# Fourth graph layer: sender rows built on TensorE without the mask product, picked on VectorE by a product and a sum, with 16-bit sender keys and relative rows

## The chip, the cores and the metric

The kernel runs on one core of a Trainium2 chip. A core has four compute engines used here: TensorE (PE, matrix products, with its weight loads listed apart as PEld), VectorE (DVE), ScalarE (ACT) and GpSimd (POOL). SyncE (SP) issues most of the transfers, GpSimd the indirect ones. Each engine works through its own row of instructions in order, and semaphores tie the rows together. The metric is the device time of one execution, in microseconds; three runs are given, with their median.

## The reference

Four graph layers run one after the other on 3125 nodes with 64 features and 53125 edges (sorted by receiver). Each adds its result to x:

```python
h = relu(layernorm(x)); x = x + L0(h)      # three rounds of degree-normed sums over the edges
h = relu(layernorm(x)); x = x + L1(h)      # weighted graph convolution
h = relu(layernorm(x)); x = x + L2(h)      # mean of the neighbours, two matrices
h = relu(layernorm(x)); x = x + L3(h)
```

The change is in the last one:

```python
def L3(nodes, edges, senders, receivers):
    x = concatenate([nodes[senders], nodes[receivers], edges])   # E x 192
    h = relu(x @ msg_W1 + msg_b1)                                # E x 128
    messages = relu(h @ msg_W2 + msg_b2)                         # E x 64
    agg = segment_sum(messages, receivers)                       # N x 64
    y = relu(concatenate([nodes, agg]) @ node_W1 + node_b1) @ node_W2 + node_b2
    y = (y - mean(y)) * rsqrt(var(y) + 1e-5) * ln_scale + ln_offset
    return nodes + y
```

## The kernel before

The edges are cut into 416 tiles of 128 edges (tile t holds edges 128 t to 128 t + 127). In the fourth layer an iteration `it` takes Q = 4 groups (q = 0 to 3) of G = 4 tiles (j = 0 to 3), and there are 26 iterations. Since the edges are sorted by receiver, the messages of a group fall on at most 42 neighbouring nodes, a window, whose sum is added to `acc_t`; `drel` is an edge's receiver relative to the window's first node.

**Sender rows.** For nearly every tile GpSimd gathers the 128 senders' rows of `table` into `X[:, q, j, 0:64]` by one indirect transfer (L1130). In the groups q = 1, 2 and 3 (`MADE`) the tile j = 2 is not gathered but made by TensorE: 13 gathers and 3 made tiles in an iteration. The nodes lie in 25 chunks of 128. A sender's number is read as low = number mod 512 (its place in a span of four chunks) and high = number div 512 (which of 7 spans). `keys` holds the tile's sender numbers, loaded by SyncE once for every partition (`load_keys`). `senders` on VectorE splits them into `keys_low` and `keys_high` and compares: `hot_low[:, u, m, :]` (m = 0 to 3) has a one where the low part names this partition of chunk m, `hot_high` where the high part names the span. `make_rows` on TensorE then writes `made`, 128 edges by 7 spans by 64 features, in one PSUM bank: first a product of `hot_high` with `others`, which puts -16 under every span but the right one, then eight products of `hot_low` with the two 16-bit halves of the features (`h_parts`), four chunks by two halves. `choose_rows` on VectorE takes the maximum over the seven spans into `X[:, q, 2, 0:64]` and signals `rows_chosen`.

**The rest of a group.** `turn_rows` on TensorE transposes the four tiles of X; ScalarE copies the result from PSUM (`x_t`); `hidden_sums` multiplies with the first weights and adds the receivers' part through `onehot_t`, a one-hot of relative rows that `receivers` on VectorE builds by comparing `drel_bc` (the group's relative rows, loaded for 126 partitions by `edge_loads`) with `row_of`; ScalarE applies the relu; `message_sums`, VectorE's `message`, TensorE's `window_sums` with the one-hots of `plain_hots`, and VectorE's `add_window` follow. The node part of the layer runs along, five iterations late (`NODES_LAG`): `node_hidden` and a product in `make_rows` of q = 1 on TensorE, then five dependent steps on VectorE, `node_norm` (L1818 to L1822), once in an iteration.

**What sets the order.** `steps` writes each engine's row from a list of pairs (lag, function): at step s a function with lag l does group s - l. TensorE's step: make_rows (lag 0), turn_rows (1), node_hidden (0), hidden_sums (2), message_sums (3), window_sums (5). VectorE's step: choose_rows (1), senders (0, for the next group), receivers (1), message (4), plain_hots (2), node_norm (in one step of four), add_window (7). The first five iterations are written out, the others are a loop (`Fori`), so the q = 3 tile of one iteration is chosen at the head of the loop's next turn.

**Ahead of the layer.** At the kernel's start VectorE and ScalarE prepare the edges' columns: `src_lo`, `src_hi`, sort keys and `drel_t`, which SyncE stores to `drel_flat` in two pieces (`drel_stored`). GpSimd waits for these stores before it clears the adjacency's edges (L1152). GpSimd sets up `others` before the fourth layer's gathers. Between the layers SyncE stores `pr_table`, the receivers' products, which `node_loads` reads back a window at a time into `prw`.

Of the kernel before, what the change touches and what calls it, by code (L numbers as in the profile page):

```python
# [5 lines left out]
F32 = mybir.dt.float32  # L6
# [18 lines left out]
G = 4  # L25
# [691 lines left out]
def dense_path(nc, sem, base_row, pair_row, x, src, dst, edge_attr, edge_weight, w1, b1, w2s, w2n, mw1, mb1, mw2, mb2,  # L717
# [3 lines left out]
    with ExitStack() as ctx:  # L721
# [6 lines left out]
        drel_flat = nc.dram_tensor("drel_flat", [T * P], F32, kind="Internal").ap()  # L728
# [18 lines left out]
        drel_t, src_t, dst_t, key_r_t, key_l_t, key_b_t, key_rest = (carve("prep", 4 * P) for _ in range(7))  # L747
        below = carve("prep", 4 * THR)
# [77 lines left out]
        w_res = src_i[:, 0:T].bitcast(F32)  # L826

# [3 lines left out]
        drel_bc = carve("l3", Q * G * P)[0:RP, :].rearrange("p (q e) -> p q e", q=Q)  # L831
# [7 lines left out]
        keys = carve("l3", NM * P).bitcast(I32).rearrange("p (u e) -> p u e", u=NM)  # L839
        keys_low = carve("l3", NM * P).bitcast(I32).rearrange("p (u e) -> p u e", u=NM)  # L840
        keys_high = carve("l3", NM * P).bitcast(I32).rearrange("p (u e) -> p u e", u=NM)
        hot_low = carve("l3", NM * 2 * P).bitcast(F16).rearrange("p (u m e) -> p u m e", u=NM, m=4)
        hot_high = carve("l3", NM * P // 2).bitcast(F16)[0:HIGH, :].rearrange("p (u e) -> p u e", u=NM)
        others = carve("l3", HIGH * D // 2).bitcast(F16)[0:HIGH, :]
# [149 lines left out]
        def on_sync(sp):  # L994
            sp.wait_ge(ev("drel_t_ready"), 1)
            flat_t = drel_t.rearrange("p (c e) -> p c e", e=P)
            sp.dma_start(drel_flat[0:3 * P * P].rearrange("(c p e) -> p c e", p=P, e=P), flat_t[:, 0:3, :]).then_inc(drel_stored, 16)
            sp.dma_start(drel_flat[3 * P * P:T * P].rearrange("(p e) -> p e", e=P), flat_t[0:T - 3 * P, 3, :]).then_inc(drel_stored, 16)
# [59 lines left out]
            sp.wait_ge(drel_stored, 32)  # L1058
# [52 lines left out]
        def on_gpsimd(pool):  # L1111
# [40 lines left out]
            pool.wait_ge(drel_stored, 32)  # L1152
# [29 lines left out]
            with pool.Fori(1, NC) as c:  # L1182
# [5 lines left out]
            pool_link(pool.memset(others, -16.0))  # L1188
            pool.affine_select(out=others.rearrange("p (s f) -> p s f", f=D), in_=others.rearrange("p (s f) -> p s f", f=D),
                               compare_op=ALU.not_equal, fill=0.0, base=0, pattern=[[-1, HIGH], [0, D]],  # L1190
                               channel_multiplier=1).then_inc(ev("chooser_ready"), 1)
# [28 lines left out]
        def on_scalar(act):  # L1220
# [163 lines left out]
        def on_tensor(pe):  # L1384
# [220 lines left out]
            def make_rows(it, q):  # L1605
# [70 lines left out]
            pe.wait_ge(ev("chooser_ready"), 2)  # L1676
# [10 lines left out]
        def on_vector(dve):  # L1687
# [101 lines left out]
            def senders(it, q):  # L1789
# [4 lines left out]
                dve.tensor_scalar(keys_low[:, u, :], keys[:, u, :], SPAN - 1, None, ALU.bitwise_and).then_inc(ev("keys_split"), 1)  # L1794
# [465 lines left out]
```

## Time and profile before

| | us |
|---|---|
| runs | 1186.30, 1184.93, 1185.72 |
| median | 1185.72 |
| the profiled execution's own time | 1185.38 |
| its span (first to last instruction) | 1183.3 |

| engine | busy us | share of the span | instructions |
|---|---|---|---|
| PE | 1041.9 | 88% | 7006 |
| PEld | 720.0 | 61% | 7006 |
| DVE | 857.3 | 72% | 2837 |
| ACT | 391.7 | 33% | 827 |
| POOL | 608.0 | 51% | 769 |

The shares are means over four layers with different limits. The fourth layer runs from about 690 us to about 1160 us, and what the change touches there is read from that stretch: which engine is busy without a gap, which wait ends last, and how long before it is needed a result is there. Times in the rows are counted from the span's start.

### The profile page before, as it was taken

To read this page: it belongs to the slowest core of one execution; us is meant where nothing else is said; L and a number is where in the kernel's file an instruction comes from. 1 tells how busy PE (TensorE), PEld (TensorE's weight loads), DVE (VectorE), ACT (ScalarE), POOL (GpSimd) and SP (SyncE) were. 2 spreads that over 40 slices of the span, in tenths; PEclk is the share of its full clock that TensorE was granted. 3 is DMA by queue.
4 is the path that set the end of the run, shared out by engine and by line. 5 is a ranking of instruction groups with operands and counts; after the bars stand their busy time and mean duration, and the time that the engine had idled before them with its cause. 6 is when DMAs were issued, how large, how long until landed. Compare 5 with 4: busy or idle time off the path is not lost.

```text
span 1183.3 us, 27291 instructions
## 1 busy us (share of the span) xinstructions
PE 1041.9 (88%) x7006; PEld 720.0 (61%) x7006; DVE 857.3 (72%) x2837; ACT 391.7 (33%) x827; POOL 608.0 (51%) x769
## 2 busy tenths in 40 slices
PE   2789886999789988888867969999999999999995
PEld 1466554455357766666653656777777777777773
DVE  7999998745788777777555686666667667667665
ACT  2577776011133222222201343333333333333321
POOL 4454342000055777777700037777767777677750
PEclk9799998999989999999967959999999999999997
DMA  2000002300020111111170066655556555565551
GB/s 62 1 0 0 0 0 92 154 1 1 1 45 18 25 26 26 26 26 26 26 232 15 17 180 138 134 136 135 126 130 136 130 129 133 132 132 130 132 111 28
DMA packets 142551, 88.47 MB, mean 75 GB/s; under 512 B 98717, under 2 KB 120794, under 8 KB 142378
## 3 DMA queue, kind: packets, MB, share of 16 engines
q1 hardware_dynamic: 124168, 70.31, 22.4%
q0 software_dynamic: 16960, 17.40, 8.5%
q8 instruction: 21, 0.34, 0.1%
q10 hardware_dynamic: 1378, 0.22, 0.1%
q14 instruction: 24, 0.20, 0.1%
HBM read 75.51 MB, written 12.35 MB: 74 GB/s over the span
## 4 chain that ended last, share of the span: by engine, by line
PE 64%; POOL 12%; issue 9%; DVE 9%; ACT 3%; DMA 1%; ACTq 1%; DVEq 0%; SPq 0%; POOLq 0%
POOL pair L1130 12%; PE seg L1502 11%; PE seg L1617 9%; PE big L1653 8%; PE seg L1661 7%; PE big L1430 5%; PE seg L1671 5%; PE big L1643 4%; ACT A L1242 2%; PE big L1654 2%; PE seg L1613 2%; PE seg L1543 2%; DVE acc_mem L1902 2%; PE big L1532 1%; PE seg L1441 1%
## 5 line engine op out<-in xcount | busy, mean ns | idle before, releaser
L1130 POOL DMA_INDIRECT A<-table,idx x338 | 330.0, 976 | 137.9 <-issue 122.5
L1130 POOL DMA_INDIRECT pair<-table,idx x192 | 188.8, 983 | 209.7 <-issue 198.4
L1430 PE MATMUL big<-acc_mem 128*128 128x500 f16 x416 | 122.2, 407 | 25.4 <-DVE acc_mem L1902 12.0
L1242 ACT CAST A<-big 128x500 f32 x208 | 125.4, 603 | 46.2 <-PE big L1433 24.2
L1365 ACT COPY A<-big 128x512 f32<-128x512 f32 x104 | 60.8, 584 | 233.5 <-PE big L1643 233.5
L1661 PEld LDWEIGHTS seg<-A 128*128 128x128 f32 x832 | 109.4, 192 | 37.1 <-issue 34.1
L1502 PE MATMUL seg<-A,acc_mem 128*128 128x512 f16 (+1 forms) x525 | 108.1, 362 | 24.4 <-DVEq L2030 16.5
L1298 ACT COPY A<-big 128x500 f32<-128x500 f32 x112 | 64.6, 577 | 187.3 <-PE big L1532 187.3
L1902 DVE TENSOR_SCALAR acc_mem<-iota_r,acc_mem 128x500 f16<-128x500 f16 x416 | 122.2, 355 | 2.5 <-PE big L1433 1.5
L1617 PE MATMUL seg<-A 128*128 128x384 f16 (+1 forms) x624 | 120.4, 336 | 0.0
L1653 PE MATMUL big<-A 128*128 128x512 f32 x208 | 106.7, 594 | 2.5 <-DMA A<-pr_table 2.5
L1532 PE MATMUL big<-A 128*128 128x500 bf16 x448 | 106.5, 381 | 2.0 <-DVE A L1751 0.9
L1543 PE MATMUL seg<-A,cur 128*64 128x160 f32 x700 | 106.4, 303 | 0.0
L1661 PE MATMUL seg<-A 128*128 128x64 f32 x832 | 104.2, 268 | 0.0
L1543 PEld LDWEIGHTS seg<-A,cur 128*64 128x64 f32 x700 | 90.8, 137 | 19.2 <-issue 18.9
L1502 PEld LDWEIGHTS seg<-A,acc_mem 128*128 128x128 f16 x525 | 47.7, 100 | 76.0 <-issue 30.4
L1830 DVE TENSOR_REDUCE A<-seg 128x64 f32<-128x448 f32 x78 | 48.7, 624 | 60.3 <-PE seg L1617 36.8
L1371 ACT ACTIVATE A<-big,A 128x512 f32<-128x512 f32 x104 | 71.5, 687 | 50.2 <-PE big L1654 50.2
L1761 DVE TENSOR_SCALAR A<-iota_r,acc_mem,A 128x500 bf16<-128x500 f16 x224 | 79.0, 414 | 6.4 <-PE big L1532 5.2
L1617 PEld LDWEIGHTS seg<-A 128*128 128x128 f16 x624 | 55.0, 98 | 46.9 <-issue 17.0
L1799 DVE TENSOR_SCALAR A<-A 128x128 f16<-128x128 int32 x312 | 72.7, 302 | 8.7
L1532 PEld LDWEIGHTS big<-A 128*128 128x128 f16 x448 | 60.1, 147 | 29.4 <-DVE A L1751 2.0
(255 smaller groups left out, 1574.6 us busy)
## 6 DMA issues: line engine op xcount, KB each, us to landing
A<-drel_flat SPq DMA_DIRECT2D x104, 252.0 KB
A<-in_edge_attr_dram SPq DMA_DIRECT2D x103, 128.0 KB
spilled_adjacency<-A SPq DMA_DIRECT2D x1, 7074.0 KB, 18.3
A<-spilled_adjacency SPq DMA_DIRECT2D x6, 1152.0 KB, 11.7
A<-table,idx POOLq DMA_INDIRECT x338
A<-in_src_dram SPq DMA_DIRECT2D x78, 64.0 KB
A<-pr_table SPq DMA_DIRECT2D x104, 31.5 KB
pair<-table,idx POOLq DMA_INDIRECT x192
```

The source lines that it names most:

```text
L1130: pool.indirect_dma_start(out=rows[:, q, j, 0:D], out_offset=None, in_=table, in_offset=bass.IndirectOffsetOnAxis(ap=idx[:, q, j:j + 1], a ...
L1242: nc.scalar.copy(A[:, :, bass.ds(bases[k], PW)], big[:, k % 4, 0:PC].rearrange("p (s d) -> p s d", d=PW)).then_inc(window_kept, 1)
L1430: nc.tensor.matmul(big[:, k % 4, 0:PC], hot_l[:, h, :, (2 * k + j) % 8], hot_r[:, 2 * (k % 4) + j, :], start=(j == 0), stop=(j == 1))
L1502: op = nc.tensor.matmul(seg[:, 2 + k % 2, 0:cols], parts[:, s, :, :], A[:, s, 4 * k * P:4 * k * P + cols], start=(s == 0), stop=(s == NC - 1))
L1532: op = nc.tensor.matmul(big[:, k % 4, 0:PC], hot_l1[:, h, m, :, (2 * k + j) % 8], hot_r1[:, 2 * (k % 4) + j, :], start=(j == 0 and m == 0) ...
L1543: op = nc.tensor.matmul(seg[0:D, 2 + buf, 0:SC], cur[:, s, :], stage1[:, buf, s, :], start=(s == 0), stop=(s == NC - 1))
L1617: op = nc.tensor.matmul(made[:, 0:held.shape[2] * D], hot_low[:, u, m, :], held[:, k, :, :], start=False, stop=(m == 0 and k == 1))
L1653: nc.tensor.matmul(big[:, 2 + r, :], mw1_se, x_t[:, r, :], start=True, stop=False)
L1661: op = nc.tensor.matmul(seg[:, 2 + r, j * D:(j + 1) * D], hid_t[:, r, j * P:(j + 1) * P], mw2_sb, start=True, stop=True)
L1761: op = dve.tensor_scalar(hot_r1[:, 2 * (k % 4) + j, :], iota_r[:, :], key_r[:, bass.ds(t, 1)], scale1[:, bass.ds(t, 1)], ALU.is_equal, ALU ...
L1799: dve.tensor_scalar(hot_low[:, u, m, :], keys_low[:, u, :], iota_4[:, m:m + 1], 1.0 / SCALE, ALU.is_equal, ALU.mult)
L1902: op = dve.tensor_scalar(hot_r[:, 2 * (k % 4) + j, :], iota_r[:, :], key_r[:, bass.ds(it * (2 * PS) + 2 * k + j, 1)], None, ALU.is_equal)
```

## The change

What it does:

- The product of `hot_high` with `others` is gone from `make_rows`; with it `others`, `hot_high`, `keys_high`, `keys_low` and their instructions. The eight products that are left run over m = 0 to 3, the first one starting the accumulation.
- `choose_rows` compares the numbers 0 to 6 with the edge's span number (`src_high`, one column of a tile) into `chunk_of` (128 by 7), multiplies `made` with it, broadcast over the 64 features, into `picked` in SBUF (128 by 448), and sums `picked` over the spans. Each of the three waits for the one before.
- The sender numbers' low parts are computed once at the start (`src_low`), cast to 16 bits by ScalarE (`low_16`) and stored in DRAM (`low_flat`); `keys` is loaded from there. `drel_flat` and `drel_bc` become 16-bit as well. SyncE makes four stores instead of two, and `drel_stored` is waited for at 64 instead of 32.
- `src_high` is written after the second layer's features are split, by two instructions of VectorE.

```diff
-        drel_flat = nc.dram_tensor("drel_flat", [T * P], F32, kind="Internal").ap()
+        drel_flat = nc.dram_tensor("drel_flat", [T * P], F16, kind="Internal").ap()
+        low_flat = nc.dram_tensor("low_flat", [T * P], F16, kind="Internal").ap()
...
         def on_sync(sp):
-            sp.wait_ge(ev("drel_t_ready"), 1)
...
+            for ready, rows, flat in (("drel_16_ready", drel_16, drel_flat), ("low_16_ready", low_16, low_flat)):
+                sp.wait_ge(ev(ready), 1)
+                rows = rows.rearrange("p (c e) -> p c e", e=P)
+                sp.dma_start(flat[0:3 * P * P].rearrange("(c p e) -> p c e", p=P, e=P), rows[:, 0:3, :]).then_inc(drel_stored, 16)
+                sp.dma_start(flat[3 * P * P:T * P].rearrange("(p e) -> p e", e=P), rows[0:T - 3 * P, 3, :]).then_inc(drel_stored, 16)
...
-                sp.dma_start(keys[:, u, :], src[bass.ds(tile * P, P)].partition_broadcast(P)).then_inc(keys_loaded[u], 16)
+                sp.dma_start(keys[:, u, :], low_flat[bass.ds(tile * P, P)].partition_broadcast(P)).then_inc(keys_loaded[u], 16)
...
         def on_gpsimd(pool):
-            pool.wait_ge(drel_stored, 32)
+            pool.wait_ge(drel_stored, 64)
             pool.memset(A[:, :, 0:PW], 0.0)
             pool.memset(A[:, :, N - PW:AW], 0.0).then_inc(ev("edges_cleared"), 1)
...
-            pool_link(pool.memset(others, -16.0))
-            pool.affine_select(out=others.rearrange("p (s f) -> p s f", f=D), in_=others.rearrange("p (s f) -> p s f", f=D),
...
         def on_scalar(act):
+            act.wait_ge(ev("drel_t_ready"), 1)
+            nc.scalar.copy(drel_16, drel_t).then_inc(ev("drel_16_ready"), 1)
...
+            act.wait_ge(ev("src_low_ready"), 1)
+            nc.scalar.copy(low_16, src_low).then_inc(ev("low_16_ready"), 1)
...
             def make_rows(it, q):
-                nc.tensor.matmul(made, hot_high[:, u, :], others, start=True, stop=False)
-                for m in (1, 2, 3, 0):
+                for m in range(4):
                     held = h_parts[:, :, m::4, :]
                     for k in range(2):
                         op = nc.tensor.matmul(made[:, 0:held.shape[2] * D], hot_low[:, u, m, :], held[:, k, :, :],
-                                              start=False, stop=(m == 0 and k == 1))
+                                              start=(m == 0 and k == 0), stop=(m == 3 and k == 1))
...
             def senders(it, q):
                 dve.wait_ge(keys_loaded[u], (it + 1) * 16)
-                dve.tensor_scalar(keys_low[:, u, :], keys[:, u, :], SPAN - 1, None, ALU.bitwise_and).then_inc(ev("keys_split"), 1)
-                dve.tensor_scalar(keys_high[0:HIGH, u, :], keys[0:HIGH, u, :], 9, None, ALU.logical_shift_right).then_inc(ev("keys_split"), 1)
-                dve.wait_ge(ev("keys_split"), it * (2 * NM) + (2 * u + 2))
                 dve.wait_ge(rows_made, it * NM + (u + 1))
                 for m in range(4):
-                    dve.tensor_scalar(hot_low[:, u, m, :], keys_low[:, u, :], iota_4[:, m:m + 1], 1.0 / SCALE, ALU.is_equal, ALU.mult)
-                dve.tensor_scalar(hot_high[:, u, :], keys_high[0:HIGH, u, :], iota_p[0:HIGH, 0:1], None, ALU.is_equal).then_inc(senders_ready, 1)
+                    op = dve.tensor_scalar(hot_low[:, u, m, :], keys[:, u, :], iota_4[:, m:m + 1], 1.0 / SCALE, ALU.is_equal, ALU.mult)
+                op.then_inc(senders_ready, 1)
...
             def choose_rows(it, q):
-                dve.wait_ge(rows_made, it * NM + (u + NM + 1))
+                m = it * NM + u
+                t = it * (Q * G) + (q * G + 2)
+                dve.tensor_scalar(chunk_of[:, u, :], iota_r[:, 0:HIGH], src_high[:, bass.ds(t, 1)], None, ALU.is_equal).then_inc(ev("chunk_found"), 1)
+                dve.wait_ge(ev("chunk_found"), m + 1)
+                dve.wait_ge(rows_made, m + (NM + 1))
+                dve.tensor_tensor(picked, made.rearrange("p (s f) -> p s f", f=D),
+                                  chunk_of[:, u, :].rearrange("p (s a) -> p s a", a=1).broadcast_to([P, HIGH, D]), ALU.mult).then_inc(ev("picked"), 1)
+                dve.wait_ge(ev("picked"), m + 1)
                 dve.wait_ge(transposed[q % 2], 1 + 2 * it + q // 2)
-                op = dve.tensor_reduce(X[:, q, 2, 0:D], made.rearrange("p (s f) -> p f s", f=D), AX.X, ALU.max)
+                op = dve.tensor_reduce(X[:, q, 2, 0:D], picked.rearrange("p s f -> p f s"), AX.X, ALU.add)
...
+            dve.tensor_scalar(src_low, raw_src, SPAN - 1, None, ALU.bitwise_and).then_inc(ev("src_low_ready"), 1)
             dve.wait_ge(ev("dst_t_ready"), 1)
...
             link(dve.memset(nb[:, NC - 1, :], 0.0))
+            link(dve.tensor_scalar(src_high.bitcast(I32), src_i[:, 0:T], 9, None, ALU.logical_shift_right))
+            link(dve.tensor_copy(src_high, src_high.bitcast(I32)))
```

On VectorE the loop's head is where the q = 3 tile of the turn before is chosen and the senders of the next made tile (u = 0) are prepared. L1829 and L1830 are choose_rows, L1793 to L1800 senders; ISA rows are waits that stand alone, and `A` is the buffer in which nearly all tiles of this layer lie. Before:

```order
L1206 ISA
L1829 ISA [waits rows_made]
L1830 TENSOR_REDUCE A<-seg 128x64 [waits transposed1]
L1793 ISA
L1794 TENSOR_SCALAR A<-A 128x128 [waits keys_loaded0]
L1795 TENSOR_SCALAR A<-A 7x128
L1796 ISA
L1797 ISA [waits keys_split]
L1799 TENSOR_SCALAR A<-A 128x128 [waits rows_made]
L1799 TENSOR_SCALAR A<-A 128x128 x3
L1800 TENSOR_SCALAR A<-A,iota_p 7x128
```

The same place now, where choose_rows is L1830 to L1837 and senders L1796 to L1799:

```order
L1206 ISA
L1830 TENSOR_SCALAR A<-iota_r,wcol 128x7
L1831 ISA
L1832 REGISTER_ALU [waits chunk_found]
L1833 TENSOR_TENSOR A<-seg,A 128x448 [waits rows_made]
L1836 ISA [waits picked]
L1837 TENSOR_REDUCE A<-A 128x64 [waits transposed1]
L1796 ISA
L1797 ISA [waits keys_loaded0]
L1799 TENSOR_SCALAR A<-A 128x128 [waits rows_made]
L1799 TENSOR_SCALAR A<-A 128x128 x3
```

The one reduction has become three instructions, each behind a wait for the one before, and the two splits and the compare on 7 partitions have left senders.

On TensorE, in the loop, make_rows of q = 3 (L1609 to L1617) with the transposes of q = 2 behind it (L1643). Before:

```order
L1609 REGISTER_ALU
L1610 REGISTER_ALU [waits senders_ready]
L1613 MATMUL seg<-A 128x448 [waits rows_chosen]
L1617 MATMUL seg<-A 128x384 x6
L1617 MATMUL seg<-A 128x448 x2
L1643 MATMUL big<-ident,A 128x128 [waits edges_loaded2,x_t_ready0,rows_chosen,gathered2]
L1643 MATMUL big<-ident,A 128x128 x3
```

Now:

```order
L1613 REGISTER_ALU
L1614 REGISTER_ALU [waits senders_ready]
L1620 MATMUL seg<-A 128x448 [waits rows_chosen]
L1620 MATMUL seg<-A 128x448
L1620 MATMUL seg<-A 128x384 x6
L1646 MATMUL big<-ident,A 128x128 [waits edges_loaded2,x_t_ready0,rows_chosen,gathered2]
L1646 MATMUL big<-ident,A 128x128 x3
```

Nine products are now eight, the two of 448 columns stand first, and the waits ahead of the group and of the transposes are the ones that stood there before.

## Rows read from the trace of the kernel before

**Rows 1.** Windows: stretch, busy PE PEld DVE ACT POOL, PEclk, DMA share, GB/s.

```profile
900.00:1000.00 100.00, 100.00 (x701) 71.42 (x700) 69.40 (x260) 32.11 (x76) 73.36 (x75) 1.00 0.57 132
```

**Rows 2.** Chain that ended last, in order: start us, us, what.

```profile
760.54 0.29 PE seg L1613
...
765.23 0.29 PE seg L1613
...
861.04 1.46 PE seg L1617 x8
...
878.62 1.46 PE seg L1617 x8
```

**Rows 3.** Timeline, PE: start us, us, what [idle before <- releaser].

```profile
904.81 0.66 PE L1671 MATMUL seg<-A 128*64 128x42 f32 x8
...
910.10 0.65 PE L1643 MATMUL big<-ident,A 128*128 128x128 f32 x4
```

**Rows 4.** Timeline, DVE, the same stretch.

```profile
905.87 0.22 DVE L1818 TENSOR_TENSOR A<-pair 128x64 f32 x1
906.22 0.22 DVE L1819 TENSOR_REDUCE st_c<-A 128x64 f32 x1
906.48 0.23 DVE L1820 TENSOR_TENSOR pair<-pair,A 128x64 f32 x1
906.90 0.22 DVE L1821 TENSOR_TENSOR xs<-xs,pair  x1 [0.20 <-DVE pair L1820]
...
908.07 0.19 DVE L1742 TENSOR_TENSOR acc_mem<-acc_mem,seg 64x42 f32 x1 [0.68 <-DVE xs L1822]
908.68 0.62 DVE L1830 TENSOR_REDUCE A<-seg 128x64 f32<-128x448 f32 x1 [0.42 <-issue]
...
909.92 0.87 DVE L1799 TENSOR_SCALAR A<-A 128x128 f16<-128x128 int32 x4
```

**Rows 5.** Lines by form, DVE: shapes, count | busy us, mean ns | idle before.

```profile
L1727 DVE TENSOR_SCALAR pair<-iota_r,drel,wcol 128x42 f32<-128x42 f16 x192 | 45.3, 329 | 0.0
...
L2020 DVE TENSOR_TENSOR cur<-big,dinv 128x512 f32<-128x512 f32 x3 | 2.1, 691 | 3.5 <-PE big L1572 3.4
...
L1717 DVE TENSOR_SCALAR st_c<-st_a 128x4 f32<-128x4 f32 x12 | 2.0, 170 | 0.4
```

**Rows 6.** Timeline, all engines, around 708 us.

```profile
708.02 0.62 DVE L1830 TENSOR_REDUCE A<-seg 128x64 f32<-128x448 f32 x1 [1.90 <-PE seg L1617]
...
708.79 0.53 PE L1613 MATMUL seg<-A 7*128 7x448 f16 x1
```

**Rows 7.** Timeline, POOL, four of the layer's gathers.

```profile
745.26 1.02 POOL L1130 DMA_INDIRECT A<-table,idx  x1 [0.30 <-issue]
...
761.80 0.94 POOL L1130 DMA_INDIRECT A<-table,idx  x1 [0.30 <-issue]
...
868.40 0.95 POOL L1130 DMA_INDIRECT A<-table,idx  x1 [3.07 <-issue]
...
910.40 1.10 POOL L1130 DMA_INDIRECT A<-table,idx  x1 [0.65 <-issue]
```

**Rows 8.** Timeline, the kernel's beginning.

```profile
15.67 0.43 DVE L1860 TENSOR_SCALAR A<-A 128x512 int32<-128x512 int32 x1 [4.83 <-issue]
...
22.93 2.87 POOL L1149 TENSOR_TENSOR pair<-xs,st_c 128x1600 f32<-128x1600 f32 x1 [4.58 <-DVE st_c L1875]
...
28.61 0.62 PE L1430 MATMUL big<-acc_mem 128*128 128x500 f16 x2 [3.09 <-DVE acc_mem L1902]
```

**Rows 9.** Timeline, DVE, where src_high comes to stand.

```profile
639.80 0.69 DVE L1960 TENSOR_REDUCE cur<-big 128x256 f32<-128x512 f32 x1 [3.56 <-PE big L1481]
```

**Rows 10.** DMA issues, the page: what, queue, count, KB each.

```profile
A<-drel_flat SPq DMA_DIRECT2D x104, 252.0 KB
```

**Rows 11.** Windows, columns as in the first group, at the layer's start.

```profile
701.00:702.00 1.00, 0.00 (x0) 0.00 (x0) 0.70 (x4) 0.00 (x0) 0.89 (x1) 0.50 0.99 249
```

**Rows 12.** Timeline, PE, where the first receivers' products have been loaded.

```profile
713.70 1.10 PE L1653 MATMUL big<-A 128*128 128x512 f32 x2 [2.48 <-DMA A<-pr_table]
```

More of the change, by code:

```diff
@@ L747, in dense_path @@
         drel_t, src_t, dst_t, key_r_t, key_l_t, key_b_t, key_rest = (carve("prep", 4 * P) for _ in range(7))
+        src_low = carve("prep", 4 * P).bitcast(I32)
+        drel_16, low_16 = (carve("prep", 2 * P).bitcast(F16) for _ in range(2))
         below = carve("prep", 4 * THR)
@@ L826, in dense_path @@
         w_res = src_i[:, 0:T].bitcast(F32)
+        src_high = wcol[:, 0:T]
         X = carve("l3", Q * G * 2 * D).rearrange("p (q j d) -> p q j d", q=Q, j=G)
@@ L830, in dense_path @@
         onehot_t = carve("l3", Q * G * P // 2)[0:RP, :].bitcast(BF16).rearrange("p (q e) -> p q e", q=Q)
-        drel_bc = carve("l3", Q * G * P)[0:RP, :].rearrange("p (q e) -> p q e", q=Q)
+        drel_bc = carve("l3", Q * G * P // 2)[0:RP, :].bitcast(F16).rearrange("p (q e) -> p q e", q=Q)
         prw = carve("l3", Q * HID // 2)[0:RP, :].bitcast(BF16).rearrange("p (q h) -> p q h", q=Q)
@@ L838, in dense_path @@
         h_parts = carve("l3", NC * D).bitcast(F16).rearrange("p (k c f) -> p k c f", k=2, f=D)
-        keys = carve("l3", NM * P).bitcast(I32).rearrange("p (u e) -> p u e", u=NM)
-        keys_low = carve("l3", NM * P).bitcast(I32).rearrange("p (u e) -> p u e", u=NM)
-        keys_high = carve("l3", NM * P).bitcast(I32).rearrange("p (u e) -> p u e", u=NM)
+        keys = carve("l3", NM * P // 2).bitcast(F16).rearrange("p (u e) -> p u e", u=NM)
         hot_low = carve("l3", NM * 2 * P).bitcast(F16).rearrange("p (u m e) -> p u m e", u=NM, m=4)
-        hot_high = carve("l3", NM * P // 2).bitcast(F16)[0:HIGH, :].rearrange("p (u e) -> p u e", u=NM)
-        others = carve("l3", HIGH * D // 2).bitcast(F16)[0:HIGH, :]
+        chunk_of = carve("l3", NM * (HIGH + 1)).rearrange("p (u s) -> p u s", u=NM)[:, :, 0:HIGH]
+        picked = carve("l3", HIGH * D).rearrange("p (s f) -> p s f", f=D)
         iota_4 = carve("l3", 4)
@@ L1056, in node_loads @@
                 sp.dma_start(prw[:, q, :], pr_table[bass.ds(node, GW), :].rearrange("r (k h) -> (r k) h", k=3)).then_inc(prw_loaded[q], 16)
-            sp.wait_ge(drel_stored, 32)
+            sp.wait_ge(drel_stored, 64)
             sp.wait_ge(ev("x_cleared"), 1)
@@ L1187, in on_gpsimd @@
             pool.iota(iota_4, [[P, 4]], base=0, channel_multiplier=1, allow_small_or_imprecise_dtypes=True).then_inc(ev("chooser_ready"), 1)
-            pool_link(pool.memset(others, -16.0))
-            pool.affine_select(out=others.rearrange("p (s f) -> p s f", f=D), in_=others.rearrange("p (s f) -> p s f", f=D),
-                               compare_op=ALU.not_equal, fill=0.0, base=0, pattern=[[-1, HIGH], [0, D]],
-                               channel_multiplier=1).then_inc(ev("chooser_ready"), 1)
+            pool.wait_ge(ev("x_cleared"), 1)
             gathers(1, X, rows_transposed)
@@ L1675, in on_tensor @@
             pe.wait_ge(ev("h_parts_ready"), 1)
-            pe.wait_ge(ev("chooser_ready"), 2)
+            pe.wait_ge(ev("chooser_ready"), 1)
             steps(pe, [(0, make_rows), (1, turn_rows), (0, node_hidden), (2, hidden_sums), (3, message_sums), (5, window_sums)])
@@ L2082, in on_vector @@
             dve.sem_inc(ev("pr_ready"), 1)
-            dve.wait_ge(ev("chooser_ready"), 2)
+            dve.wait_ge(ev("chooser_ready"), 1)
             dve.wait_ge(ev("mb2_ready"), 1)
@@ L2129 @@
 SHARED = {"ow_ready0": "pr_high", "ow_ready1": "pr_middle", "ow_ready2": "keys_loaded0", "ow_ready3": "keys_loaded1",
-          "rstd_in": "senders_ready", "rstd_out": "rows_made", "self_out": "rows_chosen", "self_kept": "keys_split",
+          "rstd_in": "senders_ready", "rstd_out": "rows_made", "self_out": "rows_chosen", "self_kept": "chunk_found",
           "neigh_out": "h_parts_ready", "acc_cleared": "rows2_read", "deg_ps": "chooser_ready", "pads": "mb2_counted",
-          "w2_t": "mb2_ready", "sum_ps0": "node_weights_ready", "sum_ps1": "node_steps", "ld_x": "x_cleared", "ld_edges": "ld_b2"}
+          "w2_t": "mb2_ready", "sum_ps0": "node_weights_ready", "sum_ps1": "node_steps", "sum_ps2": "picked", "sum_ps3": "drel_16_ready", "fills": "low_16_ready", "h_L2": "src_low_ready", "ld_x": "x_cleared", "ld_edges": "ld_b2"}
 def build(nc, *args):
```

3 lines of the change are left out of this document (removed).

## The prediction

> **What bounds the kernel now.** I read the busy times by stretch first. In the fourth layer TensorE is busy 100 of 100 us at full clock (PEclk 1.00, the 2.4 GHz level), VectorE 69 and GpSimd 73 [rows 1]. The reader should not stop at VectorE's 69: what counts is whether TensorE ever waits. The chain of waits says it does not: through the loop it lists TensorE's matmuls alone, and the same piece comes back every 878.62 - 861.04 = 17.58 us [rows 2]. That is one iteration, four groups, three of them with a made row block. So today this loop costs what TensorE's own work costs, and each matmul taken out is worth its full length, until another engine is late.
>
> Then I looked for who would be late. make_rows and turn_rows both wait for rows_chosen, which VectorE signals in choose_rows. For the first two made groups VectorE's reduction ends microseconds before TensorE needs it. For the third (q = 3) it does not, because choose_rows of q = 3 is the first thing of VectorE's next iteration, behind the five dependent operations of node_norm and behind add_window. VectorE can start those only when TensorE's window sums are over, at 904.81 + 0.66 = 905.47 [rows 3]. It then works through node_norm (from 905.87) and add_window (908.07), and its reduction starts at 908.68 and ends at 909.30 [rows 4]. TensorE begins the transposes that need it at 910.10 [rows 3]. The slack is 0.80 us in each of these iterations, and no more.
>
> **Part 1: the mask product goes.** In each made group one matmul, hot_high by others (7 partitions by 448 columns), is dropped: 78 in all. The chain gives it 0.29 us from its start to that of the next matmul [rows 2]; with TensorE never waiting, that is what it holds of the engine. Three per iteration: 0.87 us. The Trainium skill ("TensorE: Matmul & The Clock Gate", section "Wait — 56ns, not 53.3ns?") gives a matmul at the high clock its columns by 2.4 GHz and 2.5 ns, 0.19 us for 448 columns, where the row has 0.29; by the page an iteration would get back 0.57 us instead of 0.87. I take the row, since the dropped matmul also has a weight load of its own that nothing seems to cover; that its follower then shows the same 0.1 us is a rival below.
>
> **Part 2: VectorE picks by product and sum.** choose_rows becomes three dependent instructions in place of one: chunk_of (7 columns, a pointer scalar at a register's address), a wait, the product (448 elements from PSUM, one operand broadcast), a wait, the sum (448 elements from SBUF). The nearest rows: a tiny operation takes 0.17 us (4 columns, constants), one with two register-addressed pointer scalars 0.33 [rows 5]; I take 0.21. In node_norm a dependent step starts 0.13 us after the one before it has ended (906.22 against 905.87 + 0.22), or 0.04 (906.48), or 0.20 (906.90) [rows 4]; I take 0.14, twice. The product has the reduction's element count and its source, and a broadcast product of 512 elements from PSUM takes 0.69 [rows 5] against the reduction's 0.62 for 448 [rows 4]: 0.62. The sum costs what the old reduction did. In the order, one wait stands ahead of chunk_of where two stood ahead of the old reduction; I take off 0.06 for it, an estimate within the spread of those gaps. Added latency: 0.21 + 0.14 + 0.62 + 0.14 - 0.06 = 1.05 us; bounds 0.81 (0.17, gaps of 0.04, 0.62) and 1.36 (0.33, gaps of 0.20, 0.69).
>
> For q = 1 and 2 this is covered: a made block that begins at 760.54 ends 0.29 + 1.46 later, at 762.29, and the next one wants the bank at 765.23 [rows 2], 2.94 us on; product, gap, sum and wake-up take 1.6, and chunk_of is done while VectorE still waits. For q = 3 it is not covered: 1.05 us against a slack of 0.80, from which TensorE's earlier arrival (its make step is 0.29 shorter) and its wake-up still go off. The wake-up from a row: the reduction that started at 708.02 for 0.62 released a matmul at 708.79, 0.15 later [rows 6]; the transposes have one wait more behind rows_chosen, so 0.19. The new period is then a ring of two engines: VectorE from 905.47 to 909.30, 3.83, plus 1.05; wake-up 0.19; TensorE from the transposes to the end of the next window sums at that place, 17.58 less the 4.63 from 905.47 to 910.10, so 12.95, less two mask products, 12.37. Together 17.44 us instead of 17.58: of the 0.87 that is taken off TensorE only 0.14 remains. With the bounds of the latency (and 0.15 to 0.25 for the wake-up) the period lies between 17.16 and 17.81.
>
> The ring closes only when node_norm runs, five iterations late, so the groups before it keep the whole gain: 15 made groups stand behind the start at 713.70 and before the ring's first turn, 15 x 0.29 = 4.4 us (2.9 at 0.19). The ring turns 20 times: 20 x 0.14 = 2.8 us gained; bounds -8.4 and +4.6. The last iteration's remainder is about zero.
>
> **Part 3: 16-bit keys and relative rows.** VectorE loses the two key splits and the hot_high compare of each made group and reads half-width operands in the other compares (four of 128 columns held it 0.87 us [rows 4]); none of it is on the path, since those results are wanted a step later, but it lets VectorE recover from the longer choose_rows before the next step. The loads of keys and relative rows halve (252 KB to 126 KB for relative rows [rows 10]). At the layer's start the queues are full, 249 GB/s [rows 11], when the pr_table store is issued, and TensorE sat 2.48 us until its reload landed, at 713.70 [rows 12]. Four loads lose 0.5 MB, 2 us of that traffic, but most of it is drained before the store: 0 to -1.0 us, I take -0.4.
>
> At the beginning, src_low (128x512 integers, AND) joins VectorE's unbroken run before the first matmul of the adjacency, which waited 3.09 us for VectorE [rows 8]. The same instruction on the same shape stands in that run and took 0.43 [rows 8]: +0.4. GpSimd now waits for four stores, not two, the later pair issued once src_low is cast, a few microseconds behind the first. GpSimd asks for them only when its subtraction of the means is over, at 22.93 + 2.87 = 25.80 [rows 8]: nothing, or what the landing exceeds that by; behind that wait stand GpSimd's clearing of the adjacency's edges and ScalarE's first copy into it. The two steps for src_high stand before a wait in which VectorE idled 3.56 us [rows 9]: nothing; without that cover about 1 us (two of some 0.5). The dropped GpSimd setup of others stood in a wait for the table too.
>
> **The sum**, made against the profiled execution's own 1185.38 (span 1183.3): +0.4 - 0.4 - 4.4 - 2.8 = -7.2, so 1178.2 us. That execution lies 0.34 below the median of the runs, 1185.72, which is less than the runs' spread.
>
> **Rivals.** *The ring is shorter than I make it* (steps overlap more than the rows of node_norm show). Then the next bound is GpSimd: its 13 gathers take 16.54 us when nothing holds them (745.26 to 761.80), and at 868.40, and once more eight iterations on, it pauses 3.07 instead of 0.30 [rows 7]: on average 16.54 + 2.77/8 = 16.9. The loop then gains up to 20 x 0.7 = 14 us: 1167, and 1167 to 1175 on the way. For it: the dependent steps of node_norm have gaps as small as 0.04; against: three waits in a row stand there in the order.
>
> *Nothing much comes of it.* The mask product gives back only 0.19 per block (period 17.44 + 0.20 = 17.64, 20 x 0.06 lost, 2.9 gained before): about 1183.7. Or the latency sits at its upper end: 1182 to 1186.
>
> *Slower, through GpSimd.* Gathers in this loop take 0.94 us, but 1.10 at 910.40, beside the four compares at 909.92 [rows 4, 7]. Should VectorE's new 16-bit compares hold each gather up like that, an iteration would need 13 x (1.10 + 0.30) + 0.35 = 18.55, 0.97 more than today: 1185.4 - 4.4 + 21 x 0.97 = 1201. It decides from a mean gather of 1.03 on; the iteration of 16.54 has a mean of 0.97, and the compares of before ran beside it already. The Trainium skill ("SBUF — State Buffer", section "SBUF: two separate sides") has VectorE's two-port modes and GpSimd exclude each other for a whole instruction, which speaks against adding 16-bit compares; the one long gather agrees with it.
>
> **How the numbers follow.** Forecast (1175 to 1183): 0.60. Shorter ring: 0.15. Nothing much: 0.14. Slower: 0.11, through GpSimd. A measurement of this kernel can tell about 0.2%, 2.4 us, from no change, so faster means under 1183.3: 0.60 + 0.15 + 0.02 of the third, 0.77; same 0.12 of the third and 0.01 of the fourth, 0.13; slower 0.10. The range runs from 1168, which takes in most of the shorter rings, to 1187, the upper end of the third case; the far part of the slower case stays out.
>
> **What would show it.** Right: TensorE shows a wait of 0.5 to 0.7 us per iteration before the transposes of q = 3, released by the new sum, and none before the other transposes; the loop's chain names VectorE (product, sum, node_norm) where it named TensorE alone; the period is near 17.4 in the loop and near 16.4 in the first iterations. Wrong: TensorE stays full (ring shorter), the chain turns to the gathers or the gathers average over 1.03 us, or the matmul behind the window sums takes 0.1 longer than its like.

## The result

The changed kernel takes 1187.11 us in the median (32 runs), the kernel before 1185.06 (32 runs): a ratio of 1.0018, 95% interval 1.0012 to 1.0023. It is slower by about 2 us, where 7 us of gain were forecast; the time lies just above the range. One of the changed kernel's 32 runs took 3379.39 us, which nothing here explains; the ratio leaves it out. The two profiled executions differ alike: 1187.57 against 1185.38, spans 1185.8 and 1183.3.

The page of the changed kernel, its busy times, and from its costliest groups (busy us, mean ns | idle before, releaser) the three that matter:

```profile
PE 1028.1 (87%) x6928; PEld 717.5 (61%) x6928; DVE 877.6 (74%) x2762; ACT 392.5 (33%) x829; POOL 601.8 (51%) x767
...
L1646 PE MATMUL big<-ident,A 128*128 128x128 f32 x416 | 64.8, 279 | 20.3 <-DVE A L1837 19.9
...
L1837 DVE TENSOR_REDUCE A<-A 128x64 f32<-128x448 f32 x78 | 72.7, 931 | 6.5
```

TensorE's busy time fell by 13.8 us, less than the 22.6 that 78 mask products of 0.29 make, since some of its other steps take longer, behind each wait and at the layer's start (both below). And 19.9 us of waiting for L1837, the new sum, have come ahead of the transposes (L1646); one wait more for it, of 0.98 us, stands at the layer's start. The sum takes 0.931 us in the mean; the old reduction took 0.62 [rows 4]. The stretch from 900 to 1000 us in windows, which was full before [rows 1]:

```profile
900.00:1000.00 100.00, 94.05 (x665) 68.69 (x664) 72.69 (x241) 31.91 (x73) 71.24 (x74) 1.00 0.43 95
```

And what TensorE waits for in it (us in total, times, longest):

```profile
PE big L1646 <- DVE A L1837: 6.0, 6, 1.0
```

One wait of 1.0 us in each turn is all there is (a turn is one iteration of the loop, four groups). It is a new wait, for a result that has grown longer than the cover it had.

How the lead of the changed kernel comes and goes is read from one matmul of each group, the one with the receivers' one-hots. Its first execution, its 22nd (the last before the ring closes) and its 103rd in the kernel before:

```profile
714.63 0.38 PE L1654 MATMUL big<-A 126*128 126x512 bf16 x1
...
802.88 0.38 PE L1654 MATMUL big<-A 126*128 126x512 bf16 x1
...
1157.57 0.38 PE L1654 MATMUL big<-A 126*128 126x512 bf16 x1
```

The same three executions in the changed kernel:

```profile
714.70 0.38 PE L1657 MATMUL big<-A 126*128 126x512 bf16 x1
...
798.13 0.38 PE L1657 MATMUL big<-A 126*128 126x512 bf16 x1
...
1160.08 0.38 PE L1657 MATMUL big<-A 126*128 126x512 bf16 x1
```

The difference is +0.07 at the layer's start, -4.75 at the 22nd group, and +2.51 at the 103rd. So the change does give back 0.29 us per made group until node_norm joins in, and then loses 0.34 us in every turn.

Where that turn goes is seen on VectorE and TensorE, in the turn that answers to [rows 3, 4]. VectorE:

```profile
903.58 0.22 DVE L1818 TENSOR_TENSOR A<-pair 128x64 f32 x1
...
905.76 0.19 DVE L1745 TENSOR_TENSOR acc_mem<-acc_mem,seg 64x42 f32 x1 [0.68 <-DVE xs L1822]
906.32 0.23 DVE L1830 TENSOR_SCALAR A<-iota_r,wcol 128x7 f32<-128x7 f16 x1 [0.36 <-issue]
906.67 0.62 DVE L1833 TENSOR_TENSOR A<-seg,A 128x448 f32<-128x448 f32 x1
907.42 0.92 DVE L1837 TENSOR_REDUCE A<-A 128x64 f32<-128x448 f32 x1
```

TensorE: the window sums that release VectorE, the transposes that wait for it, and the next turn's window sums at that place:

```profile
902.51 0.66 PE L1674 MATMUL seg<-A 128*64 128x42 f32 x8
...
908.57 0.65 PE L1646 MATMUL big<-ident,A 128*128 128x128 f32 x4 [0.99 <-DVE A L1837]
...
920.45 0.66 PE L1674 MATMUL seg<-A 128*64 128x42 f32 x8
```

From the end of the window sums, 903.17, to that of the sum, 908.34, VectorE has 5.17 us; then 0.23 to the transposes, and 12.54 on TensorE to 921.11. Together 17.94, a turn.

### The profile page after: what moved, and what is told of

Read it like the earlier page. It is cut to its first block, busy times and chain, and to the rows that moved or that the text cites. A ratio compares the mean times of both kernels' runs of the same rounds, so it can differ in the third digit from the quotient of the medians.

```text
span 1185.8 us, 27098 instructions
## 1 busy us (share of the span) xinstructions
PE 1028.1 (87%) x6928; PEld 717.5 (61%) x6928; DVE 877.6 (74%) x2762; ACT 392.5 (33%) x829; POOL 601.8 (51%) x767
## 4 chain that ended last, share of the span: by engine, by line
PE 56%; DVE 14%; POOL 12%; issue 11%; ACT 3%; DVEq 2%; ACTq 1%; DMA 0%; SPq 0%; POOLq 0%
POOL pair L1133 12%; PE seg L1506 11%; PE seg L1620 7%; PE big L1656 6%; PE seg L1664 6%; PE big L1434 6%; PE seg L1674 4%; PE big L1646 4%; ACT A L1246 2%; PE seg L1547 2%; DVE acc_mem L1910 2%; DVE A L1837 2%; PE big L1657 2%; PE big L1536 1%; PE seg L1445 1%
## 5 line engine op out<-in xcount | busy, mean ns | idle before, releaser
L1133 POOL DMA_INDIRECT A<-table,idx x338 | 325.7, 963 | 144.8 <-issue 116.1
L1646 PE MATMUL big<-ident,A 128*128 128x128 f32 x416 | 64.8, 279 | 20.3 <-DVE A L1837 19.9
L1837 DVE TENSOR_REDUCE A<-A 128x64 f32<-128x448 f32 x78 | 72.7, 931 | 6.5
```

The lines of the kernel that those rows point to most:

```text
L1133: pool.indirect_dma_start(out=rows[:, q, j, 0:D], out_offset=None, in_=table, in_offset=bass.IndirectOffsetOnAxis(ap=idx[:, q, j:j + 1], a ...
L1646: op = nc.tensor.transpose(big[:, r, j * P:(j + 1) * P], X[:, q, j, :], ident[:, :])
L1837: op = dve.tensor_reduce(X[:, q, 2, 0:D], picked.rearrange("p s f -> p f s"), AX.X, ALU.add)
```

## The experiments

All of them change a few lines of one of the two kernels. Ratios are against runs of the kernel before on the same chip. The period of a turn is read from the node product, which TensorE runs once a turn (L1629 before, L1632 in the changed kernel), over 14 to 16 turns; for the changed kernel, start and length of two of them, 15 turns apart:

```profile
837.42 0.43 PE L1632 MATMUL seg<-acc_mem,A 128*128 x2
...
1106.15 0.43 PE L1632 MATMUL seg<-acc_mem,A 128*128 x2
```

That is 268.73 / 15 = 17.92 us; before it was 17.58 [rows 2].

| kernel | median us | ratio to before, 95% interval | turn, us |
|---|---|---|---|
| the changed kernel | 1187.11 | 1.0018 (1.0012 to 1.0023) | 17.92 |
| e1: sum reads along memory | 1188.18 | 1.0026 (1.0014 to 1.0038) | 17.97 |
| e2: product in place in PSUM | 1181.12 | 0.9962 (0.9947 to 0.9978) | 17.63 |
| e3: node_norm a step later | 1168.89 | 0.9856 (0.9838 to 0.9875) | 17.01 |
| e4: kernel before, the move of e3 | 1191.75 | 1.0051 (1.0036 to 1.0066) | 17.85 |
| e5: chunk_of ahead | 1183.15 | 0.9976 (0.9962 to 0.9990) | 17.64 |
| e6: node_norm later, behind add_window | 1163.37 | 0.9810 (0.9787 to 0.9833) | 16.71 |
| e7: kernel before, mask left out | 1162.44 | 0.9806 (0.9783 to 0.9828) | 16.71 |
| e8: e2, e5 and e6 together | 1163.00 | 0.9800 (0.9777 to 0.9824) | 16.71 |
| e9: relative rows in 32 bits | 1187.00 | 1.0030 (1.0019 to 1.0040) | 17.93 |
| e10: kernel before, the move of e6 | 1183.32 | 1.0001 (0.9992 to 1.0011) | 17.58 |

My theory after the result: the turn is the ring of two engines that the prediction describes, and its size was wrong because the sum costs 0.3 us more than the reduction whose place it takes. The rivals: the sum is slow for a reason that has nothing to do with its stride, or TensorE's wait has another cause than node_norm ahead of choose_rows, or the 16-bit tiles play a part.

### Why the sum is slow: e1 and e2

e1 turns the layout of `picked` over:

```diff
-        picked = carve("l3", HIGH * D).rearrange("p (s f) -> p s f", f=D)
+        picked = carve("l3", HIGH * D).rearrange("p (f s) -> p f s", s=HIGH)
...
-                dve.tensor_tensor(picked, made.rearrange("p (s f) -> p s f", f=D),
+                dve.tensor_tensor(picked.rearrange("p f s -> p s f"), made.rearrange("p (s f) -> p s f", f=D),
...
-                op = dve.tensor_reduce(X[:, q, 2, 0:D], picked.rearrange("p s f -> p f s"), AX.X, ALU.add)
+                op = dve.tensor_reduce(X[:, q, 2, 0:D], picked, AX.X, ALU.add)
```

> The changed kernel with the layout of picked turned over: the product writes it as feature by span, so that the sum reads it along memory, where in the changed kernel each feature's seven values lie 64 elements apart. Theory A (the sum is slow, 0.93 us instead of the 0.62 that I took from the old reduction, because it reads SBUF in strides of 64 elements, and it lies on the ring of node_norm): the sum falls to about 0.62, the period from 17.92 to about 17.6, the time from 1187 to about 1181. Rival B (it is slow because its source is SBUF and no longer PSUM, whatever the stride): the sum stays at 0.93, the time at 1187. Rival C (the stride costs wherever it stands): the sum gets shorter, the product that now writes in strides gets as much longer, the time stays at 1187.

Groups by line and shape of e1, product and sum:

```profile
L1833 DVE TENSOR_TENSOR A<-seg,A 128x448 f32<-128x448 f32 x78 | 75.6, 969 | 28.6 <-PE seg L1620 15.9 <-PE seg L1623 9.8
L1837 DVE TENSOR_REDUCE A<-A 128x64 f32<-128x448 f32 x78 | 48.4, 620 | 6.5
```

Rival C: the sum falls to 620 ns, the product, which now writes in strides of seven elements, rises to 969. The turn is 17.97 and the time has not improved. So SBUF as a source is not what costs, nor are GpSimd's gathers, which run beside it as they did: a read along memory takes 0.62. The stride in SBUF costs 0.31 to 0.35 us for 448 elements, on whichever side it stands.

e2 leaves the product where it was made, in PSUM:

```diff
-                dve.tensor_tensor(picked, made.rearrange("p (s f) -> p s f", f=D),
+                dve.tensor_tensor(made.rearrange("p (s f) -> p s f", f=D), made.rearrange("p (s f) -> p s f", f=D),
...
-                op = dve.tensor_reduce(X[:, q, 2, 0:D], picked.rearrange("p s f -> p f s"), AX.X, ALU.add)
+                op = dve.tensor_reduce(X[:, q, 2, 0:D], made.rearrange("p (s f) -> p f s", f=D), AX.X, ALU.add)
```

> The changed kernel with the product written back over made in PSUM; the sum reads there, with the strides it had. Theory A (stride in SBUF) and rival B (SBUF as source) both let the sum fall to 0.62 as the old reduction had it in PSUM: period about 17.6, time about 1181. If instead the operation is what costs (an add where there was a maximum), the sum stays at 0.93 and the time at 1187. If writing PSUM makes the product longer, its row says by how much: each 0.1 us is 2 us of time.

```profile
L1833 DVE TENSOR_TENSOR seg<-seg,A 128x448 f32<-128x448 f32 x78 | 49.3, 632 | 28.8 <-PE seg L1620 15.0 <-PE seg L1623 9.8 <-DVE A L1830 0.8
L1837 DVE TENSOR_REDUCE A<-seg 128x64 f32<-128x448 f32 x78 | 48.7, 624 | 6.5
```

The same sum over the same stride of 64 elements takes 624 ns when it reads PSUM; that also clears the add. The product costs 632 there instead of 624. The turn falls by 0.29 us, and the time to 1181.1, as expected: a change of one operand's place turns the loss of 2 us into a gain of 4. It is also the prediction with its mis-sized term put right; what is left between 1181.1 and 1178.2 is told below.

### What TensorE waits for: e3, e4, e6 and e10

e3 moves node_norm by a step, so that it no longer stands between the window sums and choose_rows of q = 3:

```diff
-            peeled = NODES_LAG
+            peeled = NODES_LAG + 1
...
-            steps(dve, [(1, choose_rows), (0, senders), (1, receivers), (4, message), (2, plain_hots), (0, node_norm),
+            steps(dve, [(1, choose_rows), (0, senders), (1, receivers), (4, message), (2, plain_hots), (1, node_norm),
```

> The changed kernel with node_norm one step later in VectorE's row (behind choose_rows of q = 3 and before a step with no made tile), everything else as it is; one more iteration is written out ahead of the loop. The ring theory (TensorE waits 0.99 us an iteration for the sum of q = 3 because node_norm stands ahead of it): TensorE's wait goes, the period falls from 17.92 to what is next, TensorE's own 16.7 or GpSimd's gathers at 16.9, and the time to about 1167. Rival D (choose_rows of q = 3 is too long by itself, its three steps take 2.0 us behind the window sums): a wait of some tenths stays at that place, period 17.2 to 17.6, 1173 to 1181. Rival E (node_norm, moved, delays the first two made tiles instead): the wait comes up at another group, time as now.

Measured: 1168.9, turn 17.01. What TensorE still waits for between 900 and 1000 us (us in total, times, longest):

```profile
PE seg L1674 <- DVE acc_mem L1745: 1.3, 5, 0.3
PE seg L1674 <- issue: 0.2, 1, 0.2
```

One such wait in its timeline:

```profile
939.26 0.66 PE L1674 MATMUL seg<-A 128*64 128x42 f32 x8 [0.29 <-DVE acc_mem L1745]
```

The wait for the sum is gone, as the ring theory said. In its place stands a smaller one: the window sums wait 0.29 us for add_window (L1745), which is now behind node_norm in a step that had been short. It is rival E at a third of its size, at another place than it named.

e4 makes the same move in the kernel before.

> The kernel before with the same move of node_norm, to see what the move does by itself. The ring theory: TensorE was never late there, the period stays 17.58 and the time 1185, within 1 us. Rival (the move helps by itself, by VectorE's or GpSimd's share of something): faster by several us.

It missed: 1191.75, slower by 6.6 us, turn 17.85. Twenty turns of 0.27 more make 5.4 us of it; in its profile the layer also began 1.4 us later. There too the window sums wait, and the trace says for the same thing:

```profile
933.99 0.66 PE L1671 MATMUL seg<-A 128*64 128x42 f32 x8 [0.20 <-DVE acc_mem L1742]
```

e6 therefore puts add_window ahead of node_norm in that step, on top of e3 (the diff is against the changed kernel; `peeled` is as in e3):

```diff
-            steps(dve, [(1, choose_rows), (0, senders), (1, receivers), (4, message), (2, plain_hots), (0, node_norm),
-                        (7, lambda it, q: add_window(1, seg[q % 2 * D:(q % 2 + 1) * D, 0, 0:GW], it, q, it * Q + (Q + SUMS1 + q)))],
+            steps(dve, [(1, choose_rows), (0, senders), (1, receivers), (4, message), (2, plain_hots),
+                        (7, lambda it, q: add_window(1, seg[q % 2 * D:(q % 2 + 1) * D, 0, 0:GW], it, q, it * Q + (Q + SUMS1 + q))), (1, node_norm)],
```

> As e3 (the changed kernel, node_norm one step later), with add_window now ahead of node_norm in that step. In e3 TensorE's window sums still wait some 0.3 us an iteration for add_window, which stands behind node_norm there. Theory: that wait was all that was left, the period falls from 17.01 to TensorE's own 16.71 (17.58 less three mask products of 0.29), the time from 1169 to about 1163. Rival F (GpSimd's 13 gathers are next): they average 0.95 us in e3, so 13 x (0.95 + 0.30) + 0.35 = 16.6; were they dearer, the period would stop at 16.8 to 17 and the time at 1166 to 1169. Rival G (node_norm now delays the senders of the next group): a wait at a made block instead, 1169.

The same stretch of e6 in windows, and two of its node products, 16 turns apart:

```profile
900.00:1000.00 100.00, 100.00 (x720) 73.47 (x718) 78.27 (x259) 34.05 (x78) 73.47 (x78) 1.00 0.48 102
```

```profile
833.77 0.39 PE L1632 MATMUL seg<-acc_mem,A 128*128 x2
...
1101.08 0.39 PE L1632 MATMUL seg<-acc_mem,A 128*128 x2
```

TensorE is full again, 720 matmuls in the stretch where the kernel before had 701, and 16 turns take 267.31: 16.71 us each, which is 17.58 less three mask products of 0.29. The time is 1163.4, 1.9% below the kernel before. GpSimd is not late at this pace (rival F), and no made block waits (rival G).

e10 is the control, that move in the kernel before.

> The kernel before with the move of e6 (node_norm one step later and behind add_window), the control to e4 and e6. e4, with node_norm ahead of add_window, lost 0.27 us an iteration. Theory: that loss was TensorE's window sums waiting for add_window; with add_window first it is gone, TensorE is full again, period 17.58, time 1185 to 1186, so that none of e6's 23 us come from the move by itself. Rival (the move itself is worth something, or what e4 lost has another cause): faster by over 2 us, or still 6 us slower.

1183.3 against 1183.6: nothing, turn 17.58. What e4 lost was the window sums' wait for add_window, and none of e6's gain comes from the move alone: the change and the move together gain 23 us, the change alone loses 2, the move alone does nothing.

### What each piece is worth: e5, e7, e8 and e9

e5 takes chunk_of out of the ring and into senders:

```diff
             def senders(it, q):
...
+                t = it * (Q * G) + ((q + 1) % Q * G + 2)
+                dve.tensor_scalar(chunk_of[:, u, :], iota_r[:, 0:HIGH], src_high[:, bass.ds(t, 1)], None, ALU.is_equal).then_inc(ev("chunk_found"), 1)
                 dve.wait_ge(keys_loaded[u], (it + 1) * 16)
...
             def choose_rows(it, q):
...
-                t = it * (Q * G) + (q * G + 2)
-                dve.tensor_scalar(chunk_of[:, u, :], iota_r[:, 0:HIGH], src_high[:, bass.ds(t, 1)], None, ALU.is_equal).then_inc(ev("chunk_found"), 1)
```

> The changed kernel with the comparison that finds the span (chunk_of) moved out of choose_rows into senders, a step ahead, so that nothing of it is left between add_window and the product. In the changed kernel 0.35 us lie between its start and the product's. Ring theory: whatever leaves the piece from TensorE's window sums to the sum of q = 3 comes off the period one for one: 17.92 to about 17.57, 20 times 0.35, the time from 1187 to about 1180. Rival (TensorE's wait there has another cause, such as a gather or the edge rows): the period stays at 17.92.

1183.15, turn 17.64: 0.28 us come off, not 0.35. From its timeline, add_window and the product behind it:

```profile
906.76 0.19 DVE L1745 TENSOR_TENSOR acc_mem<-acc_mem,seg 64x42 f32 x1 [0.68 <-DVE xs L1824]
907.37 0.62 DVE L1833 TENSOR_TENSOR A<-seg,A 128x448 f32<-128x448 f32 x1 [0.42 <-issue]
```

The product starts 0.61 us behind add_window's start, where it was 0.91 (906.67 against 905.76): 0.30 off the ring, the rest of the 0.35 is the loop's head that the product now pays. What leaves the ring leaves the turn.

e7 takes the mask product alone out of the kernel before. It leaves out the choice of the right span (the maximum then runs over all seven).

```diff
-                nc.tensor.matmul(made, hot_high[:, u, :], others, start=True, stop=False)
-                for m in (1, 2, 3, 0):
+                for m in range(4):
...
-                                              start=False, stop=(m == 0 and k == 1))
+                                              start=(m == 0 and k == 0), stop=(m == 3 and k == 1))
```

> The kernel before with the mask product alone taken out: the maximum is taken over all seven spans, so the choice of the right span is left out of the computation; hot_high is still built, keys and relative rows stay as they were. What the product is worth without anything put in its place. Theory (each costs TensorE 0.29 us, slack at q = 3 stays since nothing is added): period 17.58 - 0.87 = 16.71, but the ring of before (3.83, wake-up 0.2, TensorE 12.5) is 16.5 and GpSimd's gathers at a mean of 0.97 need 16.9: 16.7 to 16.9, time 1185.1 - 4.7 - 20 x (0.7 to 0.87) = 1163 to 1166. Rival (the mask product hides a wait or gives back only 0.19): period 17.0, 1170.

```profile
900.00:1000.00 100.00, 100.00 (x720) 73.48 (x718) 71.76 (x277) 34.08 (x78) 76.20 (x79) 1.00 0.61 138
```

1162.4, turn 16.71 and TensorE full. So a mask product is worth 0.29 us, not 0.19, and the change could have brought some 23 us here if its choice had cost nothing. It also shows that GpSimd keeps up with 16.71 even beside the 32-bit tiles: the floor of 16.9 that I had worked out for it was too high by at least 0.2.

e8 joins e2, e5 and e6.

> The changed kernel with product in place (e2), chunk_of ahead (e5) and node_norm behind add_window one step later (e6) together. If e6 leaves TensorE without a wait, the two others have nothing left to give and the time is that of e6 within 1 us, about 1163. If choose_rows is still late somewhere in e6, this is faster by what waits there.

1163.0, the time of e6. Once node_norm stands elsewhere, the length of choose_rows costs nothing.

e9 puts the relative rows back to 32 bits in the changed kernel:

```diff
-        drel_flat = nc.dram_tensor("drel_flat", [T * P], F16, kind="Internal").ap()
+        drel_flat = nc.dram_tensor("drel_flat", [T * P], F32, kind="Internal").ap()
...
-        drel_bc = carve("l3", Q * G * P // 2)[0:RP, :].bitcast(F16).rearrange("p (q e) -> p q e", q=Q)
+        drel_bc = carve("l3", Q * G * P)[0:RP, :].rearrange("p (q e) -> p q e", q=Q)
...
```

> The changed kernel with the relative rows back in 32 bits (drel_flat, drel_bc, their stores); the sender keys stay in 16. Undoes the larger part of what part 3 of the prediction is about. Theory: their width is not on the path of the loop, the period stays 17.92 and the time 1187 within 1.5 us; receivers' compare goes back from 0.35 to 0.47. Rival (the lighter loads or the shorter compare help the ring or the gathers, and the change would be slower still without them): period above 18.0, 1189 or more. Rival (the 16-bit operands hold GpSimd up): gathers shorter than 0.963 in the mean and a faster run.

Its turn is 17.93, its ratio 1.0030 with an interval that overlaps the changed kernel's: no difference that these runs can tell. The receivers' compare of the changed kernel, and below it that of e9, groups by line and shape:

```profile
L1854 DVE TENSOR_SCALAR A<-A,row_of 126x512 bf16<-126x512 f16 x104 | 36.7, 353 | 0.1
```

```profile
L1852 DVE TENSOR_SCALAR A<-A,row_of 126x512 bf16<-126x512 f32 x104 | 50.4, 484 | 0.0
```

The compare is 0.13 us shorter in 16 bits, and a gather takes 0.963 us in the mean of its group against 0.980 in e9; both are off the path. Sender keys in 32 bits beside the new choice were not tried.

## Why the prediction was wrong

**The frame held.** TensorE full before, each mask product worth 0.29 while nobody is late (e7 and the first 22 groups), the one weak place at q = 3 behind node_norm with 0.80 us of slack, the ring of two engines that closes with node_norm (e3, e6), and in the loop the wait before exactly those transposes and no others: each is in the trace as the prediction put it. The wait is 1.0 us long where 0.5 to 0.7 was forecast.

**The step that failed is "The sum costs what the old reduction did".** It measured 0.92 to 0.93 where I took 0.62. The row that I took it from read PSUM, and I carried it over to SBUF, with the same element count and the same stride, without a row for a strided read of SBUF. I had given that term no bounds at all: both ends of the latency, 0.81 and 1.36, hold the old reduction's length unchanged. With 0.31 added to the middle value the latency is 1.36, and 1.35 was measured: from add_window's start to the end of the choice VectorE takes 2.58 us, and 1.23 before [rows 4]. The rest of that sum was right nearly to the hundredth: add_window to chunk_of 0.56, chunk_of and its gap 0.35, the product and its gap 0.75. The Trainium skill ("SBUF — State Buffer", section "Door 1: The DMA port swizzle") has a note that SBUF is fast for successive accesses within a line of 16 bytes and pays for each new line. By it a stride of 64 words pays at every element, and e1 agrees (0.93 against 0.62); the page gives no price for VectorE. I had not weighed it.

**Two smaller terms of the turn.** The transposes start 0.23 behind the sum, not 0.19. And TensorE's part of the ring takes 12.54, not 12.37: its first steps behind the stall are longer than the same steps in a full row. From the chain of waits, behind the stall in the changed kernel (start us, us, what), and at the same place before:

```profile
872.75 0.66 PE big L1646 x4
873.41 0.27 PE seg L1632 x2
873.67 0.97 PE big L1656 x2
```

```profile
875.01 0.59 PE big L1643 x4
875.59 0.22 PE seg L1629 x2
875.82 0.86 PE big L1653 x2
```

That is 0.23 us over three steps, of which 0.17 is left at the turn's end. In e6, the same row of matmuls without the wait, these steps take 0.59, 0.22 and 0.86 again (at 900.18), so the longer steps go with the wait; why is not shown. Added up, 17.44 + 0.29 + 0.04 + 0.17 = 17.94, where 17.92 was measured over 15 turns; over 20 turns 0.48 each is 9.6 us, and 9.4 lie between 1178.2 and the profiled 1187.57.

**The other terms.** The 15 groups ahead of the ring were 16 steps of 0.29 in the trace, -4.8 against -4.4. At the beginning src_low took its 0.42 us, and the first product of the adjacency came 0.65 later, at 29.26 instead of 28.61.

The layer began at +0.07, but that does not confirm the two small terms of opposite sign. The store of pr_table and its reload in the changed kernel's profile (start us, us, what); before, they were issued at 701.15 and 711.72:

```profile
702.87 0.39 SPq L1069 DMA_DIRECT2D pr_table<-A  x1
...
711.94 3.55 SPq L1059 DMA_DIRECT2D A<-pr_table  x4
```

The store is issued 1.72 us later, and the reload follows after 9.07 us instead of 10.57. The shorter way is what the prediction hoped for from lighter loads, 1.5 us in place of 0.4: in all seven profiles with 16-bit relative rows it takes 9.0 to 9.3 us, in the five with 32-bit ones 9.2 to 11.0, and 10.98 in e9, which differs from the changed kernel in these rows alone. But TensorE does not wait for the reload in the changed kernel. It waits for the first new sum, ahead of a made block, where nothing covers it yet:

```profile
710.30 2.82 PE L1620 MATMUL seg<-A 128*128 128x448 f16 x8 [0.98 <-DVE A L1837]
...
713.78 1.08 PE L1656 MATMUL big<-A 128*128 128x512 f32 x2
```

From 708 to 713 TensorE's granted clock was 0.50, the 1.2 GHz level; before, it was 0.88 from 709 to 710 and 1.00 from then on. So TensorE came to the receivers' products at 713.78 by its own work and that one wait, where before it had stood idle until 713.70 [rows 12]. That the two came out alike is chance: in the profiles of the experiments the first product of the layer comes anywhere from 4.4 us earlier (e7) to 1.4 later (e4) than before.

**The rivals.** The shorter ring did not come: the gaps are those of the middle value. "Nothing much" came nearest, but by luck: the latency is at that case's upper end of 1.36, through the sum, which the case held at 0.62, and not through longer gaps and a longer chunk_of. The prediction puts that case at 1182 to 1186 and then takes 1187 for its end; the measured time is above both. GpSimd did not slow down: gathers at 0.963 in place of 0.976, so the case by which I let the time rise was none. The rise came through the term that I had held for known.

## What to carry to other kernels

A duration is carried over from one row to another only with its memory: the same shape, operation and stride took 0.62 us from PSUM and 0.93 from SBUF. When a matmul is traded for a chain on a second engine, first find the one place where that engine's result is needed soonest, and move what stands ahead of it there; here that move, worth nothing by itself (e10), turns a loss of 2 us into a gain of 23 (e6). And look at what the moved work delays in its new place (e3, e4): put it behind what others wait for.

## What the runs showed of the hardware

- VectorE, 128 partitions of 448 32-bit elements: 0.62 us when SBUF is read along memory (e1) or PSUM is read at a stride of 64 elements (e2), 0.93 when SBUF is read at that stride, 0.97 when SBUF is written at a stride of 7 elements (e1). I had expected no such difference.
- A product written back over its own PSUM operand cost 0.632 us against 0.624 into SBUF (e2).
- After a wait of 1.0 us, with the granted clock at 1.00 throughout, TensorE's next three steps took 1.90 us where they take 1.67 without a wait (the kernel before and e6). The cause was not tried.
